# Context products ahead of scores in the attention loop of a gated cross-attention and feed-forward kernel

## The chip, the cores and the metric

The kernel runs on one core of a Trainium2 chip. The metric is the device time of one execution in microseconds (us). The kernel before took 530.05 us, the median of three runs (529.6 to 530.19). Five engines work side by side and wait for one another by semaphores: TensorE (PE, with its weight loads as PEld), VectorE (DVE), ScalarE (ACT), GpSimd (POOL), and SyncE (SP), which issues most transfers.

## The reference

```python
x = x + tanh(g_xattn) * xattn(layernorm(x), ctx, ...)       # 16 x 128 tokens, width 256
x = x + tanh(g_ffn)   * ffn(layernorm(x), ...)

def xattn(x, context, ...):                                  # 16 heads of 64
    q = split_heads(x @ Wq) * 64 ** -0.5
    k, v = split(context @ Wkv)                              # plus one null key and value a head
    sim = q @ k.T
    attn = softmax(sim, axis=-1)
    out = (attn @ v) @ Wout
    return layernorm(out) * ln_scale + ln_bias

def ffn(x, w_gate, w_up, w_down):                            # weights on a 4-bit grid, 16-bit activations
    x = qdq(x); up = qdq(x @ w_up.T); gate = qdq(x @ w_gate.T)
    gate = qdq(gate * qdq(sigmoid(gate)))
    return qdq(gate * up) @ w_down.T
```

`qdq` rounds to 16-bit integers at a scale taken from the largest value of the whole tensor. For that reason the feed-forward part can begin only when the attention part has ended for all tokens.

## The kernel before

The attention part treats 16 batches in 8 groups of two (`g` from 0 to 7). A group has 8 chunks of two heads, and these are worked off in four pairs, `p` = 0 to 3. For one pair the work goes as follows.

1. `scores(g, p)` on PE (L756): 32 products for two pairs, into the score banks.
2. `maxima` on DVE (L1362, L1366): the negated row maxima `nmax`, one half pair (`h`) at a time.
3. `exps` on ACT (L997, L1000): four exponentials with row sums, then the null key's.
4. `inverse_sums` on DVE (L1371, L1374), and `normalise` on POOL (L1864).
5. `prob_transposes` on PE (L765) back into the same score banks, and `prob_copy` on DVE (L1378) into `pT`.
6. `values(g, p)` on PE (L777): the context products. They wait for the copies of their own pair.
7. `out_high` on ACT (L1005) and `out_low` on DVE (L1383): the context products, split into two parts, as `oT`.
8. The unit `W` on PE (L740) multiplies `oT` by the output weights.

Between these steps PE works on "units" for the next group: `Q0` to `Q7` (queries and keys of one chunk, L710), `V00` to `V11` (values, L718), and `X` (transposes of the tokens). A unit's result lies in one of two banks by turns, so each unit waits until the result of the unit two before it has been taken out. For a `Q` unit it is ACT that takes it out, in `split`.

All of this order is written out by hand, once for each engine, in a function `group(g)`. Each engine runs its instructions strictly in the order written. A group has two places at which scores and context products meet. They are called visits here. The first visit has the scores of pairs 2 and 3 of this group and the context products of pairs 0 and 1. The second has the scores of pairs 0 and 1 of the next group and the context products of pairs 2 and 3. The order of the units between them is given by `PLAN` for groups 0 to 5, by `PLAN_PENULT` for group 6, and by `PLAN_FINAL` for group 7. Group 7 has no next group, and its second visit has context products alone.

After group 7 come the last layer norms (`x_normalise`, L1050 on ACT, with offsets from DVE, L1492), the largest value of all tokens, and the feed-forward part.

Of the kernel before, what the change touches and what calls it, by code (L numbers as in the profile page):

```python
# [70 lines left out]
def gated_cross_attention_ffn(nc, x, ctx, g_xattn, g_ffn, Wq, Wkv, null_kv, Wout, ln_scale, ln_bias,  # L71
# [95 lines left out]
    with keep:  # L167
# [435 lines left out]
        def _(pe):  # L603
# [164 lines left out]
            def values(g, p):  # L768
                wait(pe, pt_copied, 2 * (g * NP + p) + 2)
                wait(pe, ot_lo, g * NP + p - 1)  # L770
                if isinstance(g, int) and g == NG - 1 and p == NP // 2:
                    unit_read(g, FINAL.index("V11"))
                for u in range(4):
                    c, b = 2 * p + u // GB, u % GB
                    for h in range(2):
                        rows = slice(h * DH, (h + 1) * DH)
                        last = mm(value_bank(p)[rows, u * S:(u + 1) * S], v[:, b, c, rows], pT[:, p % 2, h, u, :],  # L777
                                  start=True, stop=True)
                last.then_inc(pv_done, 1)
# [22 lines left out]
            def group(g):  # L802
                pos, parts = 0, plan(g)

                def run(part):
                    nonlocal pos
                    for u in part:
                        if u != "C":
                            unit(g, pos)
                            pos += 1  # L810

                def transposes(p):
                    for h in range(2):
                        prob_transposes(g, p, h)

                transposes(0)
                run(parts[0])
                transposes(1)
                run(parts[1])
                for p in (2, 3):  # L820
                    scores(g, p)
                for p in (0, 1):
                    values(g, p)
                run(parts[2])
                transposes(2)
                run(parts[3])
                transposes(3)
                run(parts[4])
                if not (isinstance(g, int) and g == NG - 1):
                    for p in (0, 1):  # L830
                        scores(g + 1, p)
                for p in (2, 3):
                    values(g, p)
                run(parts[5])

            group(0)
# [126 lines left out]
        def _(act):  # L963
# [38 lines left out]
            def out_high(g, p):  # L1002
                wait(act, pv_done, g * NP + p + 1)

                nc.scalar.activation(oT[0][:, 2 * p:2 * p + 2, :], value_bank(p)[:, :].rearrange("p (c t) -> p c t", t=TG),  # L1005
                                     ACT.Identity, bias=ncol[:, 1:2]).then_inc(ot_hi, 1)
# [47 lines left out]
            def group(g):  # L1054
                final = isinstance(g, int) and g == NG - 1
                pos, parts = 0, plan(g)

                def run(part):
                    nonlocal pos
                    for u in part:  # L1060
                        if u == "C":
                            ctx_high(g + 2, units(g)[1] + BODY.index("V11") + 1)
                        else:
                            split(g, pos)
                            pos += 1

                run(parts[0])
                run(parts[1])
                exps(g, 2, 0)
                exps(g, 2, 1)  # L1070
                out_high(g, 0)
                out_high(g, 1)
                run(parts[2][:1])
                exps(g, 3, 0)
                run(parts[2][1:2])
                exps(g, 3, 1)
                run(parts[2][2:])
                run(parts[3])
                run(parts[4])
                if final:  # L1080
                    x_normalise(0)
                else:
                    exps(g + 1, 0, 0)
                for p in (2, 3):
                    out_high(g, p)
                if not final:
                    exps(g + 1, 0, 1)
                    for h in range(2):
                        exps(g + 1, 1, h)
                run(parts[5])  # L1090

            group(0)
# [153 lines left out]
        def _(dve):  # L1246
# [248 lines left out]
            def group(g):  # L1495
# [35 lines left out]
                if penult:  # L1531
                    dve.wait_ge(x2_stats, 2 * (NG - 2))
                    to_root(mean_var[:, 0:EARLY, 1], rs3[:, 1, 0:EARLY], EPS_LN)

                for p in (2, 3):
                    for h in range(2):
                        maxima(g, p, h)
                for h in range(2):
                    inverse_sums(g, 2, h)
                for p in (0, 1):  # L1540
                    out_low(g, p)
                if feeds(g):
                    ln_apply(g + 2)
                run(parts[2][:1])
# [27 lines left out]
                if final:  # L1572
                    dve.wait_ge(root_out, 1)
                    x_offsets(slice(0, EARLY))
                else:
                    for p in range(2):
                        for h in range(2):
                            maxima(g + 1, p, h)
                    inverse_sums(g + 1, 0, 0)
                for p in (2, 3):  # L1580
                    out_low(g, p)
                if final:
                    x2_statistics(g - 1, y[:, :, :])
                    dve.wait_ge(x2_stats, 2 * (NG - 1))
# [19 lines left out]
            g = NG - 1  # L1604
# [398 lines left out]
```

## Time and profile before

| what | value |
|---|---|
| median of three runs | 530.05 us (529.6 to 530.19) |
| the profiled execution | 529.32 us, of which the span is 527.5 us |
| PE busy in the span | 499.5 us (95%) |
| PEld busy | 455.0 us (86%) |
| DVE busy | 392.7 us (74%) |
| ACT busy | 312.3 us (59%) |
| POOL busy | 156.4 us (30%) |

The span runs from the first to the last instruction. The chain that ended last is followed back from the end of the program, from each instruction to what released it. Where one engine holds this chain without a break, anything that makes it wait adds to the time. Elsewhere an engine's idle time is free. PE holds it for 78% of the span, DVE for 11%, ACT for 8%.

### The profile page before, as it was taken

How to read it: one execution, taken by the hardware profiler on the slowest of the kernel's cores; microseconds unless marked ns; L12 is line 12 of the kernel's file. 1: busy time of each engine (PE TensorE's matmuls, PEld its weight loads, DVE VectorE, ACT ScalarE, POOL GpSimd, SP SyncE). 2: the span in 40 equal slices, each digit the busy share in tenths (PEclk: the TensorE clock that was granted, in tenths of full speed). 3: DMA queues.
4: the chain of work that ended last, by engine and by line, in shares of the span. 5: the costliest groups of instructions: out<-in, count | busy, mean ns of one | idle time of the engine just before them, and what ended most of it. 6: DMA issues, size and time to landing. Idle time of an engine off the chain costs nothing.

```text
span 527.5 us, 10818 instructions
## 1 busy us (share of the span) xinstructions
PE 499.5 (95%) x3955; PEld 455.0 (86%) x3955; DVE 392.7 (74%) x911; ACT 312.3 (59%) x963; POOL 156.4 (30%) x160
## 2 busy tenths in 40 slices
PE   8999999999999999999999999999989999518897
PEld 7989989989998998999899899898977878406897
DVE  5779878845847584584758457967867989999996
ACT  5672752626275262626526263566787489899992
POOL 2323311313231131323113131533634559800000
PEclk9999999999999999999999999999999999858999
DMA  8942002100200200020020001005001000100033
GB/s 301 352 148 81 1 1 73 31 1 0 99 0 0 83 17 0 0 99 0 0 87 12 0 1 41 2 2 180 2 21 40 1 0 1 40 0 1 1 121 119
DMA packets 18493, 25.85 MB, mean 49 GB/s; under 512 B 1232, under 2 KB 15824, under 8 KB 18464
## 3 DMA queue, kind: packets, MB, share of 16 engines
q1 hardware_dynamic: 18208, 25.17, 14.2%
q8 instruction: 18, 0.29, 0.2%
q0 software_dynamic: 256, 0.30, 0.2%
q14 instruction: 11, 0.09, 0.1%
HBM read 21.27 MB, written 4.19 MB: 48 GB/s over the span
## 4 chain that ended last, share of the span: by engine, by line
PE 78%; DVE 11%; ACT 8%; POOL 1%; issue 1%; DMA 1%; DVEq 0%; ACTq 0%
PE bank L710 23%; PE bank L718 16%; PE bank L740 8%; PE bank L942 7%; PE bank L756 6%; PE bank L777 5%; PE bank L765 5%; PE bank L923 4%; PE bank L636 3%; DVE gate L1723 3%; ACT tpi L1207 2%; DVE amax L1679 2%; ACT probs L997 1%; ACT tui L1196 1%; PE bank L728 1%
## 5 line engine op out<-in xcount | busy, mean ns | idle before, releaser
L1864 POOL TENSOR_TENSOR probs<-probs,rinv 128x512 f32<-128x512 f32 x64 | 67.9, 1062 | 174.9 <-DVE rinv L1374 174.9
L997 ACT ACTIVATE probs<-bank,nmax 128x128 f32<-128x128 f32 x256 | 92.4, 405 | 22.1 <-DVE nmax L1366 22.1
L718 PE MATMUL bank<-wv,ctxT 128*128 128x512 f32 x384 | 94.1, 398 | 0.0
L710 PE MATMUL bank<-ctxT,wk 128*128 128x256 f32 x672 | 89.1, 282 | 0.0
L967 ACT ACTIVATE qk<-bank 128x256 f32<-128x256 f32 (+1 forms) x60 | 24.2, 406 | 109.3 <-PE bank L710 109.3
L718 PEld LDWEIGHTS bank<-wv,ctxT 128*128 128x128 f32 x384 | 70.7, 188 | 16.4 <-issue 1.4
L710 PEld LDWEIGHTS bank<-ctxT,wk 128*128 128x128 f32 x672 | 83.8, 189 | 0.2 <-DVE ctxT L1252 0.2
L997 ACT ACTIVATION_READ_ACCUMULATOR probs<-bank,nmax 128x1 f32 x256 | 62.9, 246 | 0.0
L1378 DVE COPY pT<-bank 128x512 f32<-128x512 f32 x64 | 41.5, 682 | 19.5 <-PE bank L765 19.5
L710 PE MATMUL bank<-xnT,wq 128*128 128x256 f32 x336 | 51.8, 290 | 0.0
L740 PEld LDWEIGHTS bank<-wout,oT 128*128 128x128 f32 x384 | 46.7, 188 | 0.9 <-issue 0.2
L740 PE MATMUL bank<-wout,oT 128*128 128x256 f32 x384 | 47.4, 283 | 0.0
L1362 DVE TENSOR_REDUCE nmax<-bank 128x4 f32<-128x512 f32 x64 | 43.9, 686 | 4.7 <-PE bank L756 4.7
L1293 DVE TENSOR_TENSOR v<-bank,nvb 128x512 f32<-128x512 f32 x32 | 22.0, 687 | 30.9 <-PE bank L718 30.7
L710 PEld LDWEIGHTS bank<-xnT,wq 128*128 128x128 f32 x336 | 43.6, 189 | 1.4 <-issue 1.0
L1845 POOL TENSOR_TENSOR rs<-rs,minus_half 128x2 f32<-128x2 f32 (+2 forms) x20 | 17.6, 879 | 84.0 <-DVE rs L1325 41.7
L942 PEld LDWEIGHTS bank<-wd,oI 128*128 128x128 f32 x288 | 34.6, 192 | 1.9 <-DVE oI L1252 1.9
L942 PE MATMUL bank<-wd,oI 128*128 128x256 f32 x288 | 34.8, 283 | 1.5 <-DVE oI L1252 1.5
L765 PE MATMUL bank<-ident,probs 128*128 128x128 f32 x256 | 33.1, 272 | 0.0
L923 PE MATMUL bank<-xT,wu 128*128 128x512 f32 x144 | 33.1, 390 | 0.0
L756 PE MATMUL bank<-qk 64*128 64x128 f32 x512 | 32.9, 278 | 0.0
L756 PEld LDWEIGHTS bank<-qk 64*128 64x128 f32 x512 | 29.8, 188 | 2.4 <-issue 1.0
(180 smaller groups left out, 897.9 us busy)
## 6 DMA issues: line engine op xcount, KB each, us to landing
craw<-in_ctx SPq DMA_DIRECT2D x8, 512.0 KB, 3.5
stage<-in_L_xattn_Wkv SPq DMA_DIRECT2D x8, 512.0 KB, 10.5
xa<-in_x SPq DMA_DIRECT2D x8, 256.0 KB, 2.7
xr<-in_x SPq DMA_DIRECT2D x8, 256.0 KB, 2.9
x_scratch<-y SPq DMA_DIRECT2D x7, 256.0 KB, 2.2
x2all<-x_scratch SPq DMA_DIRECT2D x1, 1536.0 KB, 7.5
xres<-x_scratch SPq DMA_DIRECT2D x6, 256.0 KB, 2.9
out<-yout SPq DMA_DIRECT2D x6, 256.0 KB, 2.2
```

What stands on the lines that cost most here:

```text
L710: last = mm(bk[:, n * TG:(n + 1) * TG], wt[a][:, k, f], act_t[b][:, k, :], start=(k == 0 and i == 0), stop=(k == kk - 1 and i == len(TERMS ...
L718: last = mm(bk[:, :], ctxT[a][:, k, b * S:(b + 1) * S], wv[w][:, k, h * 512:(h + 1) * 512], start=(k == 0 and i == 0), stop=(k == KC - 1 a ...
L740: last = mm(o, oT[a][:, k, b * S:(b + 1) * S], wout[w][:, k, :], start=(k == 0 and i == 0), stop=(k == KF - 1 and i == len(TERMS) - 1))
L756: last = mm(score_bank[p % 2][h][:, u * S:(u + 1) * S], qk[rows, c, b, :], qk[rows, c, GB + b, :], start=True, stop=True)
L765: last = nc.tensor.transpose(pt[:, u * P:(u + 1) * P], probs[:, p % 2, h, u, :], ident[:, :])
L777: last = mm(value_bank(p)[rows, u * S:(u + 1) * S], v[:, b, c, rows], pT[:, p % 2, h, u, :], start=True, stop=True)
L923: last = mm(bk[:, :], (wg, wu)[m][a][:, k, j * P:(j + 1) * P], xT[w][:, k, tg * 512:(tg + 1) * 512], start=(k == 0 and i == 0), stop=(k == ...
L942: last = mm(bank[tg % 2 * 4 + t][:, 0:D], oI[a][:, tg % 2, j, t * P:(t + 1) * P], wd[w][:, j, :], start=(j == 0 and i == 0), stop=(j == KI ...
L997: nc.scalar.activation(probs[:, p % 2, h, u, :], score_bank[p % 2][h][:, u * S:(u + 1) * S], ACT.Exp, bias=nmax[:, p % 2, h, u:u + 1], acc ...
L1362: V.tensor_reduce(nmax[:, p % 2, h, :], score_bank[p % 2][h][:, :].rearrange("p (u s) -> p u s", s=S), AX.X, ALU.max, negate=True).then_in ...
L1378: V.tensor_copy(pT[:, p % 2, h, :, :], transposed(p, h)[:, :].rearrange("p (u s) -> p u s", u=4)).then_inc(pt_copied, 1)
L1864: G.tensor_tensor(probs[:, p % 2, h, :, :], probs[:, p % 2, h, :, :], rinv[:, p % 2, h, :].rearrange("p (u o) -> p u o", o=1).to_broadcast ...
```

## The change

Three functions `group(g)` are written in another order. Nothing is added or dropped, no size changes, and every wait stands with the instruction that it stood with.

- PE: in both visits the context products are issued ahead of the scores.
- ACT: in the first visit both `out_high` come ahead of the exponentials of pair 2. In the second they come ahead of the exponentials of pair 0. Before, one half of pair 0 stood ahead of them.
- DVE: in both visits the two `out_low` come ahead of the four maxima. In the first visit they stood behind the maxima and two inverse sums, in the second behind four maxima and one inverse sum.

```diff
@@ PE, group(g)
+                for p in (0, 1):
+                    values(g, p)
                 for p in (2, 3):
                     scores(g, p)
-                for p in (0, 1):
-                    values(g, p)
                 run(parts[2])
...
+                for p in (2, 3):
+                    values(g, p)
                 if not (isinstance(g, int) and g == NG - 1):
                     for p in (0, 1):
                         scores(g + 1, p)
-                for p in (2, 3):
-                    values(g, p)
                 run(parts[5])
@@ ACT, group(g)
                 run(parts[1])
+                out_high(g, 0)
+                out_high(g, 1)
                 exps(g, 2, 0)
                 exps(g, 2, 1)
-                out_high(g, 0)
-                out_high(g, 1)
...
                 if final:
                     x_normalise(0)
-                else:
-                    exps(g + 1, 0, 0)
                 for p in (2, 3):
                     out_high(g, p)
                 if not final:
-                    exps(g + 1, 0, 1)
-                    for h in range(2):
-                        exps(g + 1, 1, h)
+                    for p in range(2):
+                        for h in range(2):
+                            exps(g + 1, p, h)
@@ DVE, group(g)
+                for p in (0, 1):
+                    out_low(g, p)
                 for p in (2, 3):
                     for h in range(2):
                         maxima(g, p, h)
                 for h in range(2):
                     inverse_sums(g, 2, h)
-                for p in (0, 1):
-                    out_low(g, p)
...
+                for p in (2, 3):
+                    out_low(g, p)
+                if not final:
                     for p in range(2):
                         for h in range(2):
                             maxima(g + 1, p, h)
                     inverse_sums(g + 1, 0, 0)
-                for p in (2, 3):
-                    out_low(g, p)
```

On PE, in the loop over groups 1 to 5, the first visit stands between the units `Q3` and `Q4` (each six products with `xnT` and twelve with `ctxT`). L777 is the context products, L756 the scores:

```order
 L710 MATMUL bank<-xnT,wq 128x256 x6
 L710 MATMUL bank<-ctxT,wk 128x256 x12
+L43 REGISTER_ALU
+L777 MATMUL bank<-pT,v 64x128 x16
 L43 ISA
 L756 MATMUL bank<-qk 128x128 x8
 L43 ISA
 L756 MATMUL bank<-qk 128x128 x8
-L43 REGISTER_ALU
-L777 MATMUL bank<-pT,v 64x128 x16
 L610 REGISTER_ALU
```

The 16 scores of a visit now stand behind its 16 context products; the units around them stay where they were. (A row counts an instruction of four passes once, so that the trace has twice as many matmuls here.)

On ACT, in group 0, the same visit stands between the splits of `Q3` and `Q4` (L967 and L971). L1005 is `out_high`, L997 the exponentials:

```order
 L967 ACTIVATE qk<-bank 128x256
 L971 ACTIVATE qk<-bank,nk_neg 128x256
-L997 ACTIVATE probs,rowsum<-bank,nmax 128x128 x4
-L1000 ACTIVATE null_exp<-nmax 128x4
-L997 ACTIVATE probs,rowsum<-bank,nmax 128x128 x4
-L1000 ACTIVATE null_exp<-nmax 128x4
-L1005 ACTIVATE oT<-bank,ncol 128x512 x2
+L1005 ACTIVATE oT<-bank,ncol 128x512 x2
+L997 ACTIVATE probs,rowsum<-bank,nmax 128x128 x4
+L1000 ACTIVATE null_exp<-nmax 128x4
+L997 ACTIVATE probs,rowsum<-bank,nmax 128x128 x4
+L1000 ACTIVATE null_exp<-nmax 128x4
 L967 ACTIVATE qk<-bank 128x256
 L971 ACTIVATE qk<-bank,nk_neg 128x256
```

The two `out_high` moved ahead of both halves of pair 2. The split of `Q4`, which PE waits for two units later, stands behind the same instructions as before.

## Rows read from the trace of the kernel before

**Rows 1.** The page's first part: busy us, share of the span, instructions.
```profile
PE 499.5 (95%) x3955; PEld 455.0 (86%) x3955; DVE 392.7 (74%) x911; ACT 312.3 (59%) x963; POOL 156.4 (30%) x160
```

**Rows 2.** Windows: a loop group, and group 7 up to the largest value (length, busy us, clock).
```profile
178.09:224.17 46.08, 46.08 (x407) 42.99 (x405) 28.90 (x78) 21.76 (x94) 10.97 (x11) 1.00 0.08 28
352.29:384.83 32.54, 30.82 (x285) 28.41 (x283) 26.60 (x84) 21.31 (x67) 15.05 (x17) 1.00 0.25 82
```

**Rows 3.** The chain that ended last, in the loop group (start, us, what).
```profile
188.42 1.99 PE bank L756 x32
190.41 1.90 PE bank L777 x32
...
224.17 0.87 PE bank L765 x8
```

**Rows 4.** Timeline of PEld around the loop group's first visit (start, us, what).
```profile
188.35 1.86 PEld L756 LDWEIGHTS bank<-qk 64*128 64x128 f32 x32
190.34 1.73 PEld L777 LDWEIGHTS bank<-pT,v 128*64 128x64 f32 x32
192.24 0.78 PEld L710 LDWEIGHTS bank<-xnT,wq 128*128 128x128 f32 x6 [0.17 <-issue]
...
196.50 0.78 PEld L710 LDWEIGHTS bank<-xnT,wq 128*128 128x128 f32 x6
```

**Rows 5.** Timeline of ACT at the same visit.
```profile
188.74 0.47 ACT L971 ACTIVATE qk<-bank,nk_neg 128x256 f32<-128x256 f32 x1
190.57 0.37 ACT L997 ACTIVATE probs<-bank,nmax 128x128 f32<-128x128 f32 x1 [1.36 <-DVE nmax L1366]
...
193.51 1.30 ACT L1005 ACTIVATE oT<-bank,ncol 128x512 fp32r<-128x512 f32 x2
194.68 0.41 ACT L967 ACTIVATE qk<-bank 128x256 f32<-128x256 f32 x1
194.96 0.49 ACT L971 ACTIVATE qk<-bank,nk_neg 128x256 f32<-128x256 f32 x1
```

**Rows 6.** Timeline of DVE at the same visit, the first maximum.
```profile
189.56 0.69 DVE L1362 TENSOR_REDUCE nmax<-bank 128x4 f32<-128x512 f32 x1 [0.18 <-PE bank L756]
```

**Rows 7.** Lines L1383 and L1005 in the loop group: duration ns min/median/max.
```profile
L1383 DVE SCALAR_TENSOR_TENSOR oT<-bank,ncol,oT x4: 721/732/742, 194.4 to 214.2; 128x512 fp32r<-128x512 f32 x4
L1005 ACT ACTIVATE oT<-bank,ncol x4: 698/715/732, 193.5 to 213.1; 128x512 fp32r<-128x512 f32 x4
```

**Rows 8.** Timeline of POOL, last normalisation of the loop group's second visit.
```profile
218.81 1.04 POOL L1864 TENSOR_TENSOR probs<-probs,rinv 128x512 f32<-128x512 f32 x1 [0.45 <-DVE rinv L1374]
```

**Rows 9.** Timeline of group 6 around pair 3's sums.
```profile
334.81 1.73 DVE L1402 TENSOR_TENSOR fint<-fraw,fs 128x1536 int16<-128x1536 f32 x1
...
337.75 1.04 POOL L1864 TENSOR_TENSOR probs<-probs,rinv 128x512 f32<-128x512 f32 x1 [0.31 <-DVE rinv L1374]
339.07 0.90 PEld L765 LDWEIGHTS bank<-ident,probs 128*128 128x128 f32 x8
```

**Rows 10.** The chain that ended last, in group 7.
```profile
358.31 1.12 PE bank L756 x16
...
359.45 0.70 DVE nmax L1362
...
364.62 1.39 ACT probs L997 x8
...
371.56 0.74 DVE fa L1492
...
372.39 1.09 ACT x2all L1050 x2
```

**Rows 11.** Timelines of ACT and PEld in group 7.
```profile
363.32 1.30 ACT L1005 ACTIVATE oT<-bank,ncol 128x512 fp32r<-128x512 f32 x2
364.46 0.42 ACT L997 ACTIVATE probs<-bank,nmax 128x128 f32<-128x128 f32 x1
371.01 1.73 PEld L777 LDWEIGHTS bank<-pT,v 128*64 128x64 f32 x32 [0.17 <-DVE pT L1378]
```

More of the change, by code:

```diff
@@ L1574, in group @@
                     x_offsets(slice(0, EARLY))
-                else:
+                for p in (2, 3):
+                    out_low(g, p)
+                if not final:
                     for p in range(2):
```

## The prediction

> **What bounds the kernel now.** I read the page's busy line first. It shows PE busy for 95% of the span [rows 1]. Such a share is an average over stages, so I took the windows next. In a loop group PE is busy in all 46.08 of 46.08 us, at the full granted clock (1.00, the 2.4 GHz level), while DVE is busy for 28.90 and ACT for 21.76 us [rows 2]. The chain of waits there consists of PE work alone, through both visits [rows 3]. So up to about 358 us only what makes PE wait counts, and what DVE and ACT do counts by its deadline alone. Group 7 is different. PE has gaps (30.82 of 32.54 us busy) [rows 2], and the chain leaves PE at the first scores of the first visit. It then runs over the maxima, the exponentials, the last inverse sum, the `pT` copies, the offsets and `x_normalise` [rows 10]. Nothing that PE could do covers that stretch. Any delay in it moves the end.
>
> **The visit, step by step.** The change adds and removes no instruction. On PE it puts 1.90 us of context products ahead of 1.99 us of scores [rows 3]. What counts is when the exponentials start. I take the loop group's first visit. Before, the scores began at 188.35 [rows 4] and the first maximum at 189.56 [rows 6], 1.21 us later. That is half of the 1.99 us plus 0.22 us for the signal. The exponentials began at 190.57 [rows 5].
>
> Now the context products begin at 188.35. The second pair of them is done after 1.90 us; with the signal that is 1.95 to 2.12 us, and I take 2.05: 190.40. ACT is free by then, as the split of `Q3` ends at 188.74 + 0.47 = 189.21 [rows 5], and the first `out_high` is over. The second `out_high` takes 0.715 us and `out_low` 0.732 us [rows 7], with 0.03 us between them and some 0.08 us of overlap into the next DVE instruction: 190.40 + 0.72 + 0.03 + 0.65 = 191.80. The scores of pair 2 would be ready at 188.35 + 1.90 + 1.21 = 191.46, so it is `out_low` that holds the maxima, not PE. The maxima start 191.80 - 189.56 = 2.25 us later, and the exponentials too, at 192.8.
>
> ACT gets a part of it back. The two `out_high`, which stood behind two halves of exponentials and took 194.68 - 193.51 = 1.17 us [rows 5], now lie in ACT's idle 1.36 us ahead of the exponentials [rows 5]. What follows them is late by 2.25 - 1.17 = 1.1 us (0.8 to 1.4).
>
> **Cost in groups 0 to 5, first visit.** Behind the exponentials ACT splits `Q4`, and `Q6` on PE waits for that bank. The split ended at 194.96 + 0.49 = 195.45 [rows 5] and will end at 196.5. `Q6`'s first weight load is at 196.50 [rows 4]. The reserve of 1.05 us is just used up. With 0.05 us for the wake-up and the error of the terms above I take 0.1 us a group, 0 to 0.3. If that cover is gone, each further tenth comes straight onto PE's chain. Six groups: 0.6 us (0 to 1.8). The later users of ACT in that visit have more room, as PE has its transposes and a unit between them.
>
> **Second visit.** The exponentials move the same way. But between the scores and the next transposes lie `V01`, `V11` and `W`. The last normalisation ended at 218.81 + 1.04 = 219.85 [rows 8] and the transposes of pair 0 begin at 224.17 [rows 3], those of pair 1 later still. Even 2.3 us later, all is in time: 0 us. `out_low` of pair 3, which `W` waits for, comes earlier. That gains nothing, since PE did not wait there.
>
> **Group 6.** Here DVE has a large weight step between the two sums of pair 3: 1.73 us from 334.81, then the last sum, then POOL from 337.75 to 338.79 [rows 9]. The transposes of pair 3 load from 339.07, their second half from about 339.6 [rows 9]. Shifted by 1.0 to 1.1 us, the normalisation ends at 339.85. PE waits about 0.25 us; I take 0.2 (0 to 0.6).
>
> **Group 7.** The first visit is on the chain. Before: scores at 358.31, maximum at 359.45 [rows 10], `out_high` at 363.32, exponentials of pair 3 at 364.46 [rows 11]. Now the start moves by 2.25 us as above, and 364.46 - 363.32 = 1.14 us come back: pair 3's exponentials end 1.1 us later. The last inverse sum, the copies of pairs 2 and 3, the offsets (371.56) and `x_normalise` (372.39) [rows 10] follow on DVE and ACT in an order that stays. The context products of pair 2 already waited for a copy at 371.01 [rows 11], so `W` shifts with them and takes up nothing. Cost: 1.1 us (0.8 to 1.4). Below 0.8 it goes only if `out_high` and `out_low` hide behind PE, for which 0.34 us (191.80 against 191.46) is all that there is.
>
> **PE's own switches.** PE works on three tile shapes: 64*128 for scores, 128*64 for contexts, 128*128 for the rest. Within one shape the loads leave no gap (32 in 1.86 us). Across a change the next load begins 190.34 - 190.21 = 0.13 us and 192.24 - 192.07 = 0.17 us after the end of the last [rows 4]. A visit has three changes before and three after, but between other pairs of shapes. No row shows context products behind full tiles, or scores behind context products. The nearest rows are the two gaps, 0.04 us apart. I take no difference, with bounds of 0.04 us a visit either way: at the 15 visits, 0.6 us. The Trainium skill, page "TensorEngine Tiling (Array Packing)", section on key properties, says that a change of the tiling mode drains TensorE, while another tile of the same mode doesn't. By that rule the number of drains is the same, and the sum stays. The gaps in the row agree with a drain; which pair of modes meets is not told apart by it, and this speaks against the faster case below.
>
> **Sum.** 0.6 + 0.2 + 1.1 = 1.9 us. The profiled execution took 529.32 us, so it would take 531.2. It lies 0.73 us under the median of the runs; on the median of 530.05 the same sum gives 531.95. Differences under 0.2% (1.06 us) can't be told from no change on this kernel.
>
> **Rivals.**
>
> - *Group 7 alone pays.* The splits of `Q4` are in time by some hundredths, and so is group 6. For: the reserve and the delay are equal within my error. Against: six groups and group 6 would all have to fall on the good side. 530.05 + 1.1 = 531.15.
> - *The reserve is overdrawn.* The maxima start up to 0.3 us later than I have them, by signal times that register waits lengthen in the loop. Each of six groups then pays 0.4, group 6 0.5 and group 7 1.4: 4.3 us, 534.35. Against: the durations are all from rows, and only the signal of the context products is not.
> - *Faster, by PE's switches.* If PE goes into the context products and from them to the scores without the gaps that it now pays (0.13 + 0.17), it saves 15 x 0.30 = 4.5 us, less 1.9: 527.45. This decides from 0.20 us a visit on (2.96 / 15). For: all 15 visits lie on PE's chain, and the new pairs of shapes were not seen. Against: the two changes that the row shows cost about alike, in either direction.
> - *The order decides nothing.* If the delay in group 7 were taken up further on, by a transfer or by POOL, the time would stay at 530.05. Against: the chain has no such piece up to `x_normalise`.
>
> **Chances.** Forecast (1.9, between 1.3 and 3) 0.54; group 7 alone 0.19; overdrawn 0.11; no effect 0.10; faster 0.06. Of group 7 alone, about half falls under 1.06 us. So slower 0.54 + 0.10 + 0.11 = 0.75, less a little for the measurement: 0.72; same 0.22; faster 0.06. The forecast's own range is 531.3 to 533.1. Holding 8 in 10 it must take in group 7 alone and some of the neighbouring cases on both sides: 530.3 to 533.9.
>
> **What would show it.** In the profile after: the exponentials of a loop group's first visit 4.4 to 4.5 us behind the visit's start instead of 2.2; maxima released by `oT`, not by the scores; `Q6` on PE with idle time put down to ACT `qk`, 0.0 to 0.3 us a group; groups of 46.1 to 46.4 us instead of 46.08; in group 7 the offsets of L1492 1.1 us later relative to the visit's start, and everything behind them with the same distance. I am wrong if the visit itself is shorter than 3.89 us on PE, if a loop group grows by over 0.3 us, or if the stretch from group 7's visit to the offsets does not grow.

## The result and the profile after

The changed kernel takes 532.50 us (median of four executions, 532.36 to 532.65). Beside it the kernel before takes 529.83 us. The ratio is 1.0049, with a 95% interval of 1.0037 to 1.0061. So the change costs 2.67 us, or 0.5%. The prediction had slower by 1.9 us. The profiled execution took 532.65 us with a span of 530.8 us, against 529.32 and 527.5 us before.

First the page's busy line and two windows of the changed kernel: the loop group and group 7 up to the largest value. They answer to [rows 1, 2].

```profile
PE 500.5 (94%) x3955; PEld 455.6 (86%) x3955; DVE 406.8 (77%) x911; ACT 315.0 (59%) x963; POOL 156.8 (30%) x160
```
```profile
179.72:225.84 46.12, 46.12 (x407) 43.00 (x405) 31.07 (x78) 22.09 (x94) 11.05 (x11) 1.00 0.09 28
354.23:388.16 33.93, 31.19 (x286) 28.49 (x285) 27.68 (x86) 22.22 (x72) 16.25 (x18) 1.00 0.25 78
```

The loop group is as long as before: 46.12 us against 46.08. The five groups in a row took 46.05 to 46.12 us. DVE is busy for 2.17 us more a group (31.07 against 28.90), although it has the same 78 instructions. Some of them have become longer. In that window the eight additions of `rowsum` (L1369) take 324 ns in the mean instead of 214, the two of `xa` (L1280) 759 instead of 406, and the copy of `ctxT` (L1250) 1.67 us instead of 1.32. This is the first hint at what the prediction missed.

The best overview of such a case is a table of distances between fixed points of PE's and DVE's timelines. The points are the first transposes of group 0, the transposes of pair 1 in group 1, those of pair 2 in group 6 (so B also takes in the first half of group 6), group 7's first visit, the offsets, and the largest value (`small`, L1646; L1644 after). Everything in us:

| kernel | A: group 0 | B: groups 1 to 5 | C: group 6 | D: visit to offsets | E: to the largest value |
|---|---|---|---|---|---|
| before | 51.94 | 245.23 | 22.06 | 13.24 | 13.01 |
| after | 53.05 | 245.22 | 22.54 | 14.49 | 13.00 |
| difference | +1.11 | -0.01 | +0.48 | +1.25 | -0.01 |

The differences make 2.82 us in all. A further 0.52 us of the two profiled executions lies ahead of the first transposes. The change reorders nothing there, and this stretch varied between 38.99 and 39.62 us over all kernels profiled here. The table shows a clear picture: nothing in the loop, and three costs outside it.

**The first visit in the loop.** PEld, ACT and DVE of the changed kernel (start, us, what):

```profile
189.98 1.73 PEld L777 LDWEIGHTS bank<-pT,v 128*64 128x64 f32 x32
191.88 1.86 PEld L756 LDWEIGHTS bank<-qk 64*128 64x128 f32 x32 [0.17 <-issue]
193.87 0.78 PEld L710 LDWEIGHTS bank<-xnT,wq 128*128 128x128 f32 x6
...
198.16 0.78 PEld L710 LDWEIGHTS bank<-xnT,wq 128*128 128x128 f32 x6
```
```profile
192.00 0.69 ACT L1005 ACTIVATE oT<-bank,ncol 128x512 fp32r<-128x512 f32 x1 [0.19 <-PE bank L777]
194.38 0.37 ACT L997 ACTIVATE probs<-bank,nmax 128x128 f32<-128x128 f32 x1 [1.70 <-DVE nmax L1364]
...
197.59 0.52 ACT L971 ACTIVATE qk<-bank,nk_neg 128x256 f32<-128x256 f32 x1
```
```profile
191.85 1.62 DVE L1381 SCALAR_TENSOR_TENSOR oT<-bank,ncol,oT 128x512 fp32r<-128x512 f32 x2 [0.83 <-ACT oT L1005]
193.39 0.68 DVE L1360 TENSOR_REDUCE nmax<-bank 128x4 f32<-128x512 f32 x1
```

The second `out_high` starts 2.02 us behind the visit (predicted 2.05). The first maximum starts 3.41 us behind it, right after `out_low` (1.21 + 2.25 = 3.46 predicted). The exponentials start 4.40 us behind it (4.45). The split of `Q4` ends at 197.59 + 0.52 = 198.11, and `Q6` loads at 198.16. That is 8.18 us behind the visit, against 8.15 before. The reserve of 1.05 us was used up to within 0.05 us, and it held.

**The start of group 1.** PE of the changed kernel, and what DVE does meanwhile:

```profile
87.70 1.58 PE L710 MATMUL bank<-ctxT,wk 128*128 128x256 f32 x12
90.33 0.98 PE L710 MATMUL bank<-xnT,wq 128*128 128x256 f32 x6 [1.05 <-DVE y L1319]
```
```profile
82.33 1.71 DVE L1250 TENSOR_TENSOR ctxT<-craw,ctxT 128x1024 fp32r<-128x1024 f32 x1
83.96 1.75 DVE L1405 TENSOR_TENSOR fraw<-fint,fs 128x1536 f32<-128x1536 int16 x1
85.82 1.75 DVE L1391 TENSOR_REDUCE fs<-fraw 128x48 f32<-128x1536 f32 x1
...
89.40 0.88 DVE L1319 SCALAR_TENSOR_TENSOR y<-bank,mv,gs 128x256 f32<-128x256 f32 x2
```

The same DVE rows of the kernel before, and then the start of `Q1` on PE:

```profile
81.20 1.23 DVE L1252 TENSOR_TENSOR ctxT<-craw,ctxT 128x1024 fp32r<-128x1024 f32 x1 [0.45 <-ACT ctxT L967]
82.34 1.75 DVE L1407 TENSOR_TENSOR fraw<-fint,fs 128x1536 f32<-128x1536 int16 x1
...
87.79 0.88 DVE L1321 SCALAR_TENSOR_TENSOR y<-bank,mv,gs 128x256 f32<-128x256 f32 x2
```
```profile
88.72 0.97 PE L710 MATMUL bank<-xnT,wq 128*128 128x256 f32 x6
```

`Q1` of group 1 needs the bank that held the result of `W`. DVE takes that result out in `attention_stats` (`y`). In group 0 DVE does so only behind two weight steps (`weight_values(1)`, `weight_scales(2)`), which exist in no loop group. From the copy of `ctxT` to `y` DVE has no row of idle time in either kernel: DVE bounds this stretch. Before, `y` ended at 87.79 + 0.88 = 88.67, 0.05 us ahead of `Q1`, so there was no reserve. The change pushes `y` back by 1.1 us relative to the first transposes (89.40 - 39.53 = 49.87 against 87.79 - 39.01 = 48.78). This has two parts. The late exponentials delay the sums and with them the start of the copy of `ctxT`, by 0.61 us (82.33 - 39.53 = 42.80 against 81.20 - 39.01 = 42.19). The copy itself takes 1.71 us instead of 1.23, because it now lies beside a normalisation of POOL (81.92 to 82.96) for 0.63 us and not for 0.09. That adds 0.48 us. (In the run of the reduction below the two lie side by side for 0.54 us, and the copy takes 1.62.) PE waits for 1.05 us.

**Group 6 and group 7.** PE, DVE and POOL of the changed kernel in group 6:

```profile
341.83 0.66 PE L765 MATMUL bank<-ident,probs 128*128 128x128 f32 x4 [0.42 <-POOL probs L1862]
```
```profile
335.67 0.65 DVE L1369 TENSOR_TENSOR rowsum<-rowsum,null_exp 128x4 f32<-128x4 f32 x1 [0.49 <-ACT null_exp L1000]
...
337.15 0.51 DVE L1369 TENSOR_TENSOR rowsum<-rowsum,null_exp 128x4 f32<-128x4 f32 x1
...
337.80 1.73 DVE L1400 TENSOR_TENSOR fint<-fraw,fs 128x1536 int16<-128x1536 f32 x1
339.44 1.00 DVE L1369 TENSOR_TENSOR rowsum<-rowsum,null_exp 128x4 f32<-128x4 f32 x1
```
```profile
335.25 1.04 POOL L1862 TENSOR_TENSOR probs<-probs,rinv 128x512 f32<-128x512 f32 x1 [8.37 <-DVE rinv L1372]
...
337.96 2.46 POOL L1862 TENSOR_TENSOR probs<-probs,rinv 128x512 f32<-128x512 f32 x1 [0.31 <-DVE rinv L1372]
340.73 1.04 POOL L1862 TENSOR_TENSOR probs<-probs,rinv 128x512 f32<-128x512 f32 x1 [0.31 <-DVE rinv L1372]
```

Here are some of the instructions that became longer. `rowsum` is an addition of 128x4 numbers and takes 0.15 us when it is alone. Beside a normalisation on POOL it took 0.65, 0.51 and 1.00 us. Each time it ends just behind POOL: 335.67 + 0.65 = 336.32 against 335.25 + 1.04 = 336.29, and 339.44 + 1.00 = 340.44 against 337.96 + 2.46 = 340.42. POOL is held up too. Beside the weight step `fint` its normalisation takes 2.46 us instead of 1.04.

The kernel before has such meetings too (POOL and DVE, group 6):

```profile
334.97 2.47 POOL L1864 TENSOR_TENSOR probs<-probs,rinv 128x512 f32<-128x512 f32 x1 [1.14 <-DVE rinv L1374]
```
```profile
334.53 0.15 DVE L1371 TENSOR_TENSOR rowsum<-rowsum,null_exp 128x4 f32<-128x4 f32 x1
...
336.45 1.00 DVE L1371 TENSOR_TENSOR rowsum<-rowsum,null_exp 128x4 f32<-128x4 f32 x1
```

So the weight step held up a normalisation, and that one the addition behind the step, before as well. New is the addition ahead of the weight step, 0.51 us instead of 0.15. In the whole kernel 9 of the 64 additions took over 0.2 us before, and 33 of 64 do now. From the visit's start to POOL's last normalisation it is 340.73 - 328.23 = 12.50 us, against 337.75 - 326.59 = 11.16 before. That is 1.34 us later: about 1.0 by the delay, and 0.36 by this addition. Between the transposes of pair 3 and the unit behind them PE loses 0.64 us (342.24 - 340.81 = 1.43 against 339.97 - 339.18 = 0.79). `W` gives 0.15 us back (5.76 us of weight loads instead of 5.91), and 0.48 us is left.

The Trainium skill, page "SBUF — State Buffer", section "Who interferes with whom", says that a VectorE instruction with two SBUF inputs contends with a GpSimd instruction that reads SBUF. The section "Summary: rules for kernel authors" of that page says that the one issued second is blocked until the other is done. The ends of the additions agree with that to 0.03 us. POOL's normalisation beside `fint` ended 0.89 us behind it, 0.15 us less than its whole 1.04.

The chain of waits of the changed kernel in group 7, which answers to [rows 10]:

```profile
360.41 1.92 PE bank L777 x32
...
363.07 0.75 DVE oT L1381
...
369.24 1.40 ACT probs L997 x8
...
370.76 0.39 DVE rowsum L1369
...
374.91 0.73 DVE fa L1490
...
375.73 1.09 ACT x2all L1050 x2
```

The chain now runs over `out_high` and `out_low` ahead of the maxima. From the visit to the offsets it takes 374.91 - 360.41 = 14.50 us, against 371.56 - 358.31 = 13.25 before. Behind the offsets all distances are as before.

### The profile page after: what moved, and what is told of

Read it like the earlier page. It is cut to its first block, busy times and chain, and to the rows that moved or that the text cites. A ratio compares the mean times of both kernels' runs of the same rounds, so it can differ in the third digit from the quotient of the medians.

```text
span 530.8 us, 10828 instructions
## 1 busy us (share of the span) xinstructions
PE 500.5 (94%) x3955; PEld 455.6 (86%) x3955; DVE 406.8 (77%) x911; ACT 315.0 (59%) x963; POOL 156.8 (30%) x160
## 4 chain that ended last, share of the span: by engine, by line
PE 60%; DVE 12%; ACT 9%; POOL 1%; issue 1%; DVEq 0%; ACTq 0%
PE bank L710 19%; PE bank L718 11%; PE bank L942 7%; PE bank L740 6%; PE bank L777 5%; PE bank L756 4%; PE bank L923 4%; PE bank L765 4%; DVE gate L1721 3%; ACT tpi L1205 2%; DVE amax L1677 2%; ACT probs L997 2%; ACT tui L1194 1%; ACT tui_more L1194 1%; DVE oT L1381 1%
## 5 line engine op out<-in xcount | busy, mean ns | idle before, releaser
L997 ACT ACTIVATE probs<-bank,nmax 128x128 f32<-128x128 f32 x256 | 92.6, 407 | 25.1 <-DVE nmax L1364 25.1
L967 ACT ACTIVATE qk<-bank 128x256 f32<-128x256 f32 (+1 forms) x60 | 25.2, 422 | 99.7 <-PE bank L710 99.7
L997 ACT ACTIVATION_READ_ACCUMULATOR probs<-bank,nmax 128x1 f32 x256 | 63.4, 248 | 0.0
L1381 DVE SCALAR_TENSOR_TENSOR oT<-bank,ncol,oT 128x512 fp32r<-128x512 f32 x32 | 23.9, 751 | 16.0 <-ACT oT L1005 14.1
L1369 DVE TENSOR_TENSOR rowsum<-rowsum,null_exp 128x4 f32<-128x4 f32 x64 | 22.0, 345 | 15.0 <-ACT null_exp L1000 14.3
L971 ACT ACTIVATE qk<-bank,nk_neg 128x256 f32<-128x256 f32 (+1 forms) x60 | 30.5, 511 | 4.5 <-PE bank L636 4.1
```

Of the source, the lines that this page charges most:

```text
L971: return nc.scalar.activation(dst, src, ACT.Identity, bias=nk_neg[:, 0:1])
L997: nc.scalar.activation(probs[:, p % 2, h, u, :], score_bank[p % 2][h][:, u * S:(u + 1) * S], ACT.Exp, bias=nmax[:, p % 2, h, u:u + 1], acc ...
L1381: V.scalar_tensor_tensor(out=oT[1][:, 2 * p:2 * p + 2, :], in0=value_bank(p)[:, :].rearrange("p (c t) -> p c t", t=TG), scalar=ncol[:, 1:2 ...
```

## The experiments

The theory was this. The delay of the exponentials is as predicted and costs nothing in the loop. It is paid once in group 0, through DVE's weight steps, and once in groups 6 and 7. The rival was that the loop pays and the ends do not, or that PE itself works differently. The kernel before took 529.82 to 530.01 us as the median of 21 to 27 executions beside these runs. Differences below are worked out from the medians.

### One part undone

**Group 0's weight step behind the statistics**, on the changed kernel:

```diff
                     weight_values(1)
-                    weight_scales(2)
                 if not final:
                     attention_stats(g, y)
+                if first:
+                    weight_scales(2)
```

> The changed kernel, with one step of group 0 on DVE (the block scales of the third feed-forward weight, 2.4 us) moved behind the statistics that free W's bank. Theory A: in the changed kernel PE waits 1.04 us at the start of group 1 because these statistics come late behind group 0's weight steps; with the step moved that idle time goes, and the whole is 1.0 us faster than the changed kernel, 1.6 to 1.8 us slower than before. Rival B: that gap comes from something else in the second visit, and the time stays 2.7 us over before.

Measured: 531.22 us, ratio 1.0026 (1.0016 to 1.0035). That is 1.40 us above the kernel before, 1.27 less than the changed kernel. PE's wait is gone:

```profile
87.29 1.58 PE L710 MATMUL bank<-ctxT,wk 128*128 128x256 f32 x12
88.71 0.88 PE L710 MATMUL bank<-xnT,wq 128*128 128x256 f32 x6
```

Stretch A is 51.68 us, and all others are as in the changed kernel. So 1.1 us of the cost, and 0.26 us more that the kernel before also paid, hung on DVE's order in group 0.

**The new order in the loop groups 1 to 5 only** (groups 0, 6 and 7 in the old one):

```diff
+    def moved(g, visit):
+        n = g if isinstance(g, int) else 1
+        return 1 <= n < LOOPED if visit == 1 else 1 <= n < LOOPED
...
-                for p in (0, 1):
-                    values(g, p)
+                if moved(g, 1):
+                    for p in (0, 1):
+                        values(g, p)
                 for p in (2, 3):
                     scores(g, p)
+                if not moved(g, 1):
+                    for p in (0, 1):
+                        values(g, p)
```

> The new order in groups 1 to 5 alone (both visits, all three engines); groups 0, 6 and 7 in the old order. Theory A: the loop's reserve just holds, each group takes 46.1 us as before, and the whole is within 0.3 us of before. Rival B: the loop pays 0.1 to 0.3 us a group: 0.5 to 1.5 us slower than before.

Measured: 529.85 us, ratio 1.0001 (0.9992 to 1.0011). By the trace five groups in the new order cost nothing: stretch B is 245.29 us, against 245.23 before. (The interval of the time alone would leave room for 0.6 us.) The theory that the loop pays falls.

**The old order in group 7 only** (everything else as changed; `moved(g, 1)` is false for the last group):

> The new order everywhere but in group 7, whose visit is in the old order. Theory A: the stretch from group 7's visit to the offsets shrinks by 1.25 us to what it was before, and the whole is 1.4 us slower than before (group 0's 1.0 and group 6's 0.5 stay). Rival B: a delay there is taken up further on, and the whole stays 2.7 us slower than before.

Measured: 531.60 us, ratio 1.0031 (1.0018 to 1.0043), 0.90 us less than the changed kernel. Stretch D is 13.27 us against 14.49. The chain of this kernel shows the delay without the rest. Its last exponentials end at 369.63 + 0.10 = 369.73, and those of the changed kernel at 370.63 + 0.10 = 370.73, with both visits at 360.41. That is 1.00 us.

### PE's order alone

**PE in the new order, ACT and DVE in the old one.** The diff is in PE's `group(g)` alone; the first visit is shown, and the second is swapped in the same way:

```diff
+                for p in (0, 1):
+                    values(g, p)
                 for p in (2, 3):
                     scores(g, p)
-                for p in (0, 1):
-                    values(g, p)
```

> The swap on PE alone: context products ahead of scores, with ACT and DVE in the old order. Theory A (a reserve of 1.05 us, set by ACT): the maxima start with the scores, 1.9 us later than before, and nothing comes back on ACT, since out_high still stands behind the exponentials. The split of Q4 is 1.9 us late, 0.85 us over the reserve in each of groups 0 to 5: loop groups of 46.9 us. Groups 6 and 7 and the start of group 1 lose 1.5, 1.9 and 1.6 us: 9 to 10 us slower than before. Rival B (PE does not wait for the split but for something that does not follow it): loop groups stay near 46.1 us and the whole loses under 5 us.

Measured: 542.82 us, ratio 1.025 (1.023 to 1.027), 13.0 us slower. The expectation of 9 to 10 us was too low, and the stretches say where: A grew by 2.58 and B by 4.38 us, about as expected, but C by 3.08 instead of 1.5 and D by 1.93. In group 6 `W` waited 1.79 us for the last `out_low`, which stood behind the late maxima on DVE. Where the reserve is overdrawn, PE's row says so (PE and ACT in a loop group):

```profile
202.00 0.99 PE L710 MATMUL bank<-xnT,wq 128*128 128x256 f32 x6 [0.63 <-ACT qk L971]
```
```profile
200.00 1.31 ACT L1005 ACTIVATE oT<-bank,ncol 128x512 fp32r<-128x512 f32 x2
201.15 0.44 ACT L967 ACTIVATE qk<-bank 128x256 f32<-128x256 f32 x1
201.41 0.54 ACT L971 ACTIVATE qk<-bank,nk_neg 128x256 f32<-128x256 f32 x1
```

With `out_high` behind the exponentials ACT gets nothing back. The split of `Q4` is late, and PE waits 0.63 us for it. The loop groups take 46.95 to 47.03 us. So the three parts of the change belong together: PE's part alone costs 13 us, and ACT's and DVE's parts take 10 of them back. PE gains nothing by the new pairs of tile shapes. The changes of shape cost 0.13 us (ahead of 188.35), 0.13 and 0.17 us before [rows 4], and 0.13 us (ahead of 189.98), 0.17 us (ahead of 191.88) and 0.13 us (ahead of 193.87) in the changed kernel.

### Other places for `out_low`

**`out_low` behind the four maxima**, on the changed kernel, first visit:

```diff
-                for p in (0, 1):
-                    out_low(g, p)
                 for p in (2, 3):
                     for h in range(2):
                         maxima(g, p, h)
+                for p in (0, 1):
+                    out_low(g, p)
```

> The changed kernel, with out_low behind the four maxima in the first visit (still ahead of the inverse sums). It asks what holds the maxima. Theory A: out_low holds them by 0.3 us (maxima 3.40 us behind the visit's start in the changed kernel, scores ready at 3.11). They start 3.1 us behind the visit's start, group 7's stretch to the offsets shrinks by 0.3 us, and the whole is 0.3 to 0.6 us faster than the changed kernel. Rival B: the inverse sums, which then stand behind out_low, are late by 1.3 us and take the gain back: no change, or up to 1 us slower than the changed kernel.

Measured: 533.28 us, ratio 1.0057 (1.0042 to 1.0073), about 0.6 us more than the changed kernel's 1.0049; the intervals overlap. By the trace D is 14.81 us, 0.32 more, and C is 0.42 more. The maxima of group 7 do start earlier, 3.11 us behind the visit. But two rows of DVE show what takes it back:

```profile
363.74 0.69 DVE L1360 TENSOR_REDUCE nmax<-bank 128x4 f32<-128x512 f32 x1 [2.80 <-PE bank L756]
...
370.77 0.98 DVE L1369 TENSOR_TENSOR rowsum<-rowsum,null_exp 128x4 f32<-128x4 f32 x1 [0.23 <-ACT null_exp L1000]
```

The first sums now come late, POOL's normalisations with them, and the last addition meets one of them for 0.98 us. In group 6 the weight step now begins while a normalisation runs, and there it is the weight step that takes longer, 2.46 us instead of 1.73:

```profile
337.34 2.46 DVE L1400 TENSOR_TENSOR fint<-fraw,fs 128x1536 int16<-128x1536 f32 x1
```

### DVE and POOL side by side

**Group 6's `weight_integers(2)` behind the last sum**, and the step after it behind the last copies, on the changed kernel:

```diff
-                if penult:
-                    weight_integers(2)
...
                     inverse_sums(g, 3, 1)
+                    weight_integers(2)
                     run(parts[2][1:])
                     copies(2)
-                    weight_values(2)
...
                 copies(3)
+                if penult:
+                    weight_values(2)
```

> The changed kernel, with group 6's weight step on DVE (1.73 us) moved behind the last inverse sum of pair 3, and the step after it (1.75 us) behind the pT copies of pair 3. Theory A: in the changed kernel PE waits 0.65 us in group 6 for POOL's normalisation of pair 3, which is late because DVE does the weight step first; that idle time goes, and the whole is 0.5 to 0.6 us faster than the changed kernel (2.1 us over before). Rival B: the normalisation is late because the exponentials are; then PE still waits there, and the time stays 2.7 us over before.

Measured: 532.70 us, ratio 1.0051 (1.0036 to 1.0066), no gain. The theory behind it falls: that the sum of pair 3 was late because it stood behind the weight step. The sum was earlier, and POOL's last normalisation began 1.42 us earlier behind the transposes of pair 2 (338.82 - 337.31 = 1.51 us against 340.73 - 337.80 = 2.93), but for nothing: it was the long one, and ended 3.97 us behind them in both. POOL, DVE and PE of this run:

```profile
338.82 2.46 POOL L1862 TENSOR_TENSOR probs<-probs,rinv 128x512 f32<-128x512 f32 x1 [0.31 <-DVE rinv L1372]
```
```profile
338.66 1.73 DVE L1400 TENSOR_TENSOR fint<-fraw,fs 128x1536 int16<-128x1536 f32 x1
```
```profile
341.34 0.66 PE L765 MATMUL bank<-ident,probs 128*128 128x128 f32 x4 [0.42 <-POOL probs L1862]
```

In each of these kernels the normalisation that begins behind `fint` takes 2.46 us. So it was not the order but the neighbourhood. Two more runs test this.

**The same weight step behind the copies**, where no normalisation runs:

```diff
-                if penult:
-                    weight_integers(2)
...
                     copies(2)
-                    weight_values(2)
+                    weight_integers(2)
                 run(parts[3])
                 copies(3)
+                if penult:
+                    weight_values(2)
```

> The changed kernel, but in group 6 VectorE's weight step (integers and values of weight 2) stands behind the copies of pairs 2 and 3, so that no normalisation of GpSimd runs beside it. Theory A (the 0.63 us of group 6 are VectorE and GpSimd holding each other up): GpSimd's normalisations take 1.04 us all four, the transposes of pair 3 wait under 0.1 us instead of 0.42, and the time is 0.4 to 0.6 us below the changed kernel's +2.67. Theory B (the exponentials of pair 3 come too late whatever stands beside them): the wait stays at 0.3 to 0.4, the time within 0.2 us of +2.67. A new wait for the weight step further on is possible in both; it would show as idle time of TensorE in group 6 or at the start of group 7.

Measured: 532.31 us, ratio 1.0048 (1.0034 to 1.0062). The trace shows what was expected. All four normalisations take 1.04 us, PE's wait is gone, and C is 21.89 us, 0.65 less than in the changed kernel. The median is only 0.2 us lower. With five executions the interval is too wide to tell 0.65 from nothing, so the gain in time is not shown.

**The sum as a one-input reduction**, on the changed kernel. The row sums and the null key's exponential now lie in one tile:

```diff
+        sums = sb("sums", [P, 2, 2, 2, 4])
-                V.tensor_tensor(rowsum[:, p % 2, h, :], rowsum[:, p % 2, h, :], null_exp[:, p % 2, h, :],
-                                ALU.add).then_inc(total_done, 1)
+                V.tensor_reduce(rowsum[:, p % 2, h, :], sums[:, p % 2, h, :, :].rearrange("p s u -> p u s"),
+                                AX.X, ALU.add).then_inc(total_done, 1)
```

> The changed kernel, but the addition of the null key's exponential to the row sum on VectorE is written as a reduction with one input (both terms lie side by side in one tile) instead of an addition with two inputs. In the changed kernel the two-input addition took 0.15 us alone, but 0.38 to 1.00 us beside GpSimd's normalisation, and ended 0.02 to 0.04 us behind it each time. Theory A (two inputs make it wait for GpSimd): no such addition takes over 0.3 us, the last one in group 7 ends 0.2 us earlier, the stretch from group 7's visit to the offsets is 14.2 to 14.3 instead of 14.50, the transposes of pair 3 in group 6 wait 0.2 us less, and the time is 0.3 to 0.6 us below the changed kernel's +2.67 us. Theory B (VectorE waits for something else that comes at the same time): the durations stay, the time stays at +2.6 to +2.8.

Measured: 530.87 us, ratio 1.0020 (1.0011 to 1.0029). This is 1.63 us less than the changed kernel and far more than the 0.3 to 0.6 expected. Rows of DVE, and one of POOL beside the second of them:

```profile
336.26 0.16 DVE L1369 TENSOR_REDUCE rowsum<-sums 128x4 f32<-128x8 f32 x1 [0.54 <-ACT sums L1000]
...
338.19 0.15 DVE L1369 TENSOR_REDUCE rowsum<-sums 128x4 f32<-128x8 f32 x1
...
368.94 0.16 DVE L1369 TENSOR_REDUCE rowsum<-sums 128x4 f32<-128x8 f32 x1 [0.54 <-ACT sums L1000]
```
```profile
336.71 3.46 POOL L1862 TENSOR_TENSOR probs<-probs,rinv 128x512 f32<-128x512 f32 x2 [0.32 <-DVE rinv L1372]
```

All 64 reductions of this kernel take 0.13 to 0.17 us. The row that tells is the one of 338.19: POOL was normalising then (336.71 to 340.17, two in a row), and the reduction wasn't held. Where the gain lies is in the stretches: A 52.78 (-0.27), B 244.93 (-0.29), C 21.63 (-0.91), D 14.27 (-0.22), together 1.69 us. D is as expected. C gives back PE's wait and 0.25 us more, as `W` takes 5.51 us there instead of 5.76. B gives 0.06 us a group. For these last two no row shows a wait that went away, so their cause stays open. One rival of the reduction itself is untested: `sums` is twice as large as the tile `null_exp` that it replaces, so the tiles made behind it, `probs`, `pT` and `oT` among them, may lie elsewhere in SBUF.

### Edits that help the old order

These were meant to find out whether the places that the change made visible also cost something before.

**Group 7's statistics early**, on the kernel before. DVE had 1.79 us of idle time ahead of the last `out_low`, and the statistics of group 6 stood behind it:

```diff
                     x_offsets(slice(0, EARLY))
+                    x2_statistics(g - 1, y[:, :, :])
+                    dve.wait_ge(x2_stats, 2 * (NG - 1))
+                    to_root(mean_var[:, EARLY:known, 1], rs3[:, 1, EARLY:known], EPS_LN)
```

> The kernel before, with one edit in group 7 on DVE: the statistics of group 6's result (1.9 us) ahead of the two last out_low, in the 1.79 us in which DVE waits for ACT's out_high. Theory A: group 7's tail is held by DVE; the statistics of W's two halves start as soon as W ends, 0.75 us earlier, and the whole is 0.7 us faster than before (0.999 in ratio). Rival B: the two last out_low come late by what the statistics take over the gap, and W waits for them: no change or slower.

Measured: 529.46 us, ratio 0.9990 (0.9981 to 0.9999), 0.55 us faster. Stretch E falls from 13.01 to 12.65 us.

**Both: the statistics early and group 0's weight step behind its statistics**, on the kernel before:

> The kernel before, with two edits: the statistics of stats_early, and the block scales of the third weight behind the statistics that free W's bank in group 0 (as in the kernel called boundary). Theory A: the second edit takes away the 0.2 us that PE waits at the start of group 1 before, so that the whole is 0.9 us faster than before. Rival B: nothing or less than 0.3 us from the second edit, as other work of DVE then comes late: as stats_early.

Measured: 529.24 us, ratio 0.9985 (0.9976 to 0.9994), 0.77 us faster. A falls to 51.69, E to 12.63.

**These two and the sum by reduction**, on the kernel before:

> The kernel before with three edits: in group 0 the weight step behind the attention statistics, in group 7 the statistics of group 6 ahead of the last split of the context products, and the sum by a one-input reduction. The first two together gave -0.77 us. If the addition of pair 3 in group 7 (0.65 us before, 0.15 alone) stands on the chain, the third brings up to 0.5 us more: -1.0 to -1.3. If GpSimd's normalisation only moves to another neighbour, nothing more: -0.7 to -0.8.

Measured: 528.58 us, ratio 0.9977 (0.9968 to 0.9986), 1.26 us faster than the kernel before. It is the fastest of all. The size was as expected, but the place was not: D stays at 13.24 us. The third edit brings 0.49 us if each run is held against the kernel before that ran beside it (0.66 by the bare medians). Of this 0.44 us is in B (245.27 to 244.83, 0.09 us a group). The loop's cause is open here too.

**The changed kernel with all side costs taken away** (both edits, the reduction, and group 6's weight step late):

> The changed kernel with all of its side costs taken away: the weight step of group 0 behind the statistics, that of group 6 behind the copies, the statistics in group 7 early, the sum by reduction. Theory: of the changed kernel's +2.67 us only what the late exponentials of group 7's first visit cost stays, 1.0 us above the run of the old order with the same edits. With that at -0.8 to -1.3, this one comes to -0.3 to +0.4 us. If it comes to +1 or more, there is a cost of the new order that is not found yet; if it comes to the same as the old order's, group 7's delay is not a cost by itself.

Measured: 529.45 us, ratio 0.9994 (0.9985 to 1.0003), 0.39 us under the kernel before. This is 0.87 us above the run before this one, the old order with the same edits except group 6's. The stretches of the two tell what the new order costs when nothing else is in the way:

| kernel | A | B | C | D | E |
|---|---|---|---|---|---|
| old order, edits | 51.63 | 244.83 | 22.01 | 13.24 | 12.63 |
| new order, edits | 51.63 | 244.93 | 21.63 | 14.28 | 12.62 |

Group 7's delay alone is 1.04 us. Group 6 gives 0.38 us back: `W` takes 5.51 us instead of 5.88. `out_low` of pair 3, which `W` needs, comes earlier in the new order. But `W` took 5.76 us in the changed kernel with the same early `out_low`, so that is not shown to be the reason. It is not group 6's weight step either, as C is 21.63 us in the run of the reduction alone.

## Why the prediction was right, and where not

The time (531.95 predicted, 532.50 measured) lies inside the range, and slower was the likeliest. Part of that is luck: the loop was put too dear and the ends too cheap, and one cost was missed altogether. By its steps:

- **The visit, step by step: right.** The second `out_high` at 2.02 us (2.05), the maxima at 3.41 (3.46), the exponentials at 4.40 (4.45), and a final delay of ACT of 1.03 us in the loop (8.13 - 7.10) and 1.00 us in group 7 (1.1).
- **Groups 0 to 5, first visit: 0.6 predicted, none measured.** The split of `Q4` came 8.13 us behind the visit, and the estimate had 8.15 (196.5 - 188.35). The mis-sized part is the 0.05 us for the wake-up and the error that the prediction added on top. In the trace `Q6` is 0.03 us late at most, and with the new order in the loop alone B grew by 0.06 us in all. The rival in which the splits are in time by some hundredths described this place better. The run of PE's order alone shows how close it was: past the reserve PE pays.
- **Second visit, "0 us": wrong in group 0.** The step looked only at what waits for the probabilities, and only in a loop group. In group 0 DVE has two weight steps of 1.75 us ahead of the statistics that free `W`'s bank. It cost 1.11 us: 0.61 by the late start of the copy of `ctxT`, and 0.48 as POOL held this copy up. Moving one of the steps took 1.27 us off. The view that would have told it is DVE's timeline in group 0: not one row of idle time between its instructions from the copy of `ctxT` to `y`, and `y` 0.05 us ahead of `Q1`.
- **Group 6: 0.2 predicted, 0.48 measured**, inside its bounds of 0 to 0.6. The mechanism was right, with pair 3's transposes waiting. The shift was put too small: POOL's last normalisation came 1.34 us later, not 1.0 to 1.1, as the addition ahead of the weight step was held for 0.36 us.
- **Group 7: 1.1 predicted, 1.25 measured**, inside 0.8 to 1.4. It is 1.04 us by the delay, and 0.22 us by the addition that waits for POOL. The same addition took 0.39 us on the chain here, where the run with the old order has 0.17.
- **PE's switches: no difference, as taken.** The visit lasts 3.89 us in both kernels (193.87 - 189.98 and 192.24 - 188.35). The case of a faster kernel had no ground. (That no row showed context products behind full tiles was not quite so: those of 371.01 [rows 11] are such a pair, but behind a wait for a copy.)

The sum of the three measured costs is 1.11 + 0.48 + 1.25 = 2.84 us, against 1.9 predicted. The loop was 0.6 too dear, the ends 1.5 too cheap.

## What to carry to other kernels

A loop with PE at 100% hides a delay of a microsecond as long as the deadline of each bank holds, so the cost of a new order is to be looked for at the peeled groups: at the first, which has extra work, and at the last, which is latency bound. Check there for each engine whose instructions shift, not only for the one whose data is wanted next, which bank it frees and how much idle time it has. Work put ahead of a chain's first step delays the last group by the part that no engine gets back later: here the maxima came 2.2 us later, and as `out_high` now filled ACT's idle time, 1.0 us was left. Where two engines hold each other up, a shift also changes who meets whom, and durations taken from the old trace no longer hold.

## What the runs showed of the hardware

- A tiny DVE addition with two inputs in SBUF (128x4) takes 0.15 us alone and, in the changed kernel, 0.32 to 1.00 us beside a POOL multiplication of 128x512 (33 additions). It ends 0.01 to 0.03 us behind it each time. Written as a reduction with one input it took 0.13 to 0.17 us in all 64 cases. The page "SBUF — State Buffer" of the Trainium skill says in the section "Who interferes with whom" that a `tensor_reduce` never contends on trn2, and the rows agree. In this kernel the rewriting brought 1.63 us in the new order and about 0.5 us in the old one, part of it by a cause that stays open.
- It works the other way too. A POOL normalisation of 1.04 us took 2.46 us beside a DVE multiplication of 128x1536 with two inputs (1.73 us), in two runs with the step at different places. In both, DVE's step had begun 0.16 us earlier, and POOL ended 0.89 us behind its end (340.42 against 337.80 + 1.73 = 339.53, and 338.82 + 2.46 = 341.28 against 338.66 + 1.73 = 340.39). With the step elsewhere it took 1.04 us. Where the DVE step began during a normalisation, it took 2.46 us itself.
- The two instructions of `xa` on DVE (128x256, with one tensor from SBUF) took 0.73 us together without a normalisation beside them, and 1.43 us beside one. That normalisation took 1.12 us.
- TensorE's change of tile shape costs 0.13 us between weight loads, and 0.17 us where it leaves the shape 128*64 of the context products. All six pairs of the three shapes occur in the two visits above, and they fit this.
